# Expert weights fetched apart from their rows, the first projections freed from the small rows, and a new plan of the orders

**Trace summary.** The page is one execution under the profiler, slowest core; times in us unless marked ns, Lnnn a source line. Parts: engine busy times, 40 slices in busy tenths (PEclk is TensorE's granted clock), DMA queues, the critical chain, the costliest instruction groups (busy, mean ns, idle before and its releaser), DMA issues.

```text
span 1114.0 us, 25222 instructions
## 1 busy us (share of the span) xinstructions
PE 1047.4 (94%) x8956; PEld 815.4 (73%) x8956; DVE 742.7 (67%) x1787; ACT 645.3 (58%) x1397; POOL 294.7 (26%) x384
## 2 busy tenths in 40 slices
PE   4999999999999999999999998989889998999998
PEld 3777787776877667778565555888777877778897
DVE  2766778857877768776798896553475457766342
ACT  1443455565454874644666776654448786787653
POOL 0234342322232120332221124023330006412244
PEclk8999999999999999999998999999989999999999
DMA  7600000000000000000000003688955431000000
GB/s 268 196 1 1 1 21 1 21 1 11 3 2 10 12 11 1 11 2 1 11 21 2 12 23 120 200 264 282 324 188 186 149 108 41 11 11 2 11 11 11
DMA packets 43178, 71.40 MB, mean 64 GB/s; under 512 B 6768, under 2 KB 30384, under 8 KB 42800
## 3 DMA queue, kind: packets, MB, share of 16 engines
q1 hardware_dynamic: 41008, 65.59, 18.1%
q0 software_dynamic: 2048, 4.20, 1.2%
HBM read 60.39 MB, written 9.18 MB: 62 GB/s over the span
## 4 chain that ended last, share of the span: by engine, by line
PE 70%; DVE 11%; DMA 6%; issue 5%; POOL 4%; SPq 3%; ACT 2%; POOLq 0%; ACTq 0%; DVEq 0%
PE bank L1394 6%; PE bank L974 5%; PE bank L921 4%; PE bank L1262 4%; PE bank L905 4%; PE bank L1166 4%; PE bank L963 3%; DVE nm_sb L1990 3%; PE bank L1016 3%; PE bank L1131 3%; PE bank L1272 3%; PE bank L919 2%; PE bank L1110 2%; PE bank L1151 2%; DVE raw_sb L1825 2%
## 5 line engine op out<-in xcount | busy, mean ns | idle before, releaser
L1990 DVE TENSOR_REDUCE nm_sb<-bank 128x1 fp32r<-128x512 f32 x256 | 160.2, 682 | 36.5 <-PE bank L1131 36.3
L1594 ACT ACTIVATE pb_sb<-bank 128x512 f32<-128x512 f32 x256 | 138.9, 603 | 47.9 <-PE bank L1151 47.3
L2296 POOL TENSOR_TENSOR ps_sb<-pb_sb 128x512 f32<-128x512 f32 x64 | 82.5, 1291 | 183.7 <-ACT pb_sb L1479 97.0
L2259 POOL TENSOR_SCALAR rt_sb<-mv_sb 128x2 f32<-128x2 f32 (+1 forms) x64 | 12.3, 193 | 329.7 <-DVE mv_sb L2022 118.1
L1262 PE MATMUL bank<-xgT_sb,stream_sb 128*128 128x128 f32 x736 | 95.1, 281 | 3.7 <-ACT xgT_sb L1633 3.6
L2111 DVE SCALAR_TENSOR_TENSOR hb_sb<-bank,stream_sb,gl_sb 128x128 f32<-128x128 f32 x184 | 54.8, 345 | 65.3 <-ACT gl_sb L1642 65.3
L1479 ACT ACTIVATE pb_sb<-bank 128x512 f32<-128x512 f32 x128 | 69.6, 597 | 47.6 <-PE bank L963 46.8
L1825 DVE TENSOR_REDUCE raw_sb<-bank 128x2 f32<-128x512 f32 x128 | 81.5, 683 | 23.5 <-PE bank L932 23.0
L1262 PEld LDWEIGHTS bank<-xgT_sb,stream_sb 128*128 128x128 f32 x736 | 87.8, 194 | 8.7 <-issue 3.7
L1642 ACT ACTIVATE gl_sb<-bank,stream_sb 128x128 f32<-128x128 f32 x184 | 56.6, 364 | 48.4 <-PE bank L1262 46.7
L1394 PE MATMUL bank<-fw_sb,hb_sb 128*128 128x128 f32 x576 | 77.2, 277 | 0.3 <-DVE nm_sb L2183 0.3
(11 more groups left out here) (325 smaller groups left out, 2515.9 us busy)
## 6 DMA issues: line engine op xcount, KB each, us to landing
stream_sb<-in_experts SPq DMA_DIRECT2D x46, 772.0 KB
ctxT_sb<-in_ctxT SPq DMA_DIRECT2D x16, 256.0 KB, 2.7
slots_in<-on_sb SPq DMA_DIRECT2D x2, 1472.0 KB, 9.9
xg_sb<-slots_in SPq DMA_DIRECT2D x46, 64.0 KB
slots_out<-yt_sb SPq DMA_DIRECT2D x46, 64.0 KB
fw_sb<-in_fw SPq DMA_DIRECT2D x6, 384.0 KB
ctxN_sb<-in_ctxN SPq DMA_DIRECT2D x8, 256.0 KB, 2.6
x_sb<-in_x SPq DMA_DIRECT2D x8, 128.0 KB, 5.1
```

Source lines behind the costliest of these rows:

```text
L1594: f(pb2[:, n % 3, c, :], tile(("B.st", u, m_, c))[:, :], ACT.Exp, scale=SC2).then_inc(S["B_p"], 1)
L1990: v.tensor_reduce(nm[:, u % 2, n % 2, at:at + 1], tile(("B.score", u, n, c))[:, :], AX.X, ALU.max, negate=True).then_inc(S["B_mx"], 1)
L2296: g.tensor_tensor(ps0[:, q, :, :], pb[:, :, 0, :], pb[:, :, 1, :], ALU.add).then_inc(S["L_xb"], 1)
```

**Old kernel.**

| what | value |
|---|---|
| time, median of 3 runs (range) | 1115.32 us (1113.77 to 1121.84) |
| profiled execution, its span | 1115.82 us, 1114.0 us |
| busy: PE, DVE, ACT, POOL | 1047.4, 742.7, 645.3, 294.7 us |
| PE busy and granted clock, 10 to 20 us | 2.83 of 10 us, 0.87 |
| PE busy and granted clock, 20 to 30 us | 9.85 of 10 us, 0.79 |
| PE busy and granted clock, 690 to 700 us | 6.35 of 10 us, 0.83 |
| PE busy, 700 to 820 us | 109.76 of 120 us |
| DMA share, 680 to 720 and 720 to 800 us | 0.53, 0.88 |
| scatters of the first half begin, last one issued | 660.77 us, 683.80 us |
| chain that ended last, by engine | PE 70%, DVE 11%, DMA 6%, issue 5% |

**Reference program.**

```python
x = x + _L0_xattn_ref(_layernorm(x), ctx_2048, Wq, Wkv, null_kv, Wout, ln_scale, ln_bias)   # 16 heads of 64
x = x + _L0_ffn_ref(_layernorm(x), ...)
x = x + _L1_xattn_ref(_layernorm(x), ctx_2048, ...)      # depooling by a scan
x = x + _L1_ffn_ref(_layernorm(x), ...)
x = x + _L2_xattn_ref(_layernorm(x), ctx_2048, ...)      # 16 heads of 8
x = x + _L2_ffn_ref(_layernorm(x), ...)                  # 8 experts, the best 2 of a row
x = x + _L3_xattn_ref(ctx_2048, _layernorm(x), ...)      # 8 heads of 16
x = x + _L3_ffn_ref(_layernorm(x), ...)                  # 8 experts and a shared one

# _L2_ffn_ref, D = 128, F = 512, E = 8, K = 2
probs = softmax(x @ router_w.T)
token_probs, probs_idx = top_k(probs, 2)
for e in range(8):
    y = gelu(x @ wg_w[e].T + wg_b[e])
    h = y * (x @ w1_w[e].T + w1_b[e])
    out += (h @ w2_w[e].T + w2_b[e]) * gate[e]           # gate is 0 where e is not among the 2
```

**Patch.** The load of a chunk is split into two steps. `S.wts` loads the weights as soon as the routing indices of the half are there and the slot is free; `S.tile` loads the rows and alone waits for the scatters. The ten rows and `pli` are issued where they were, but count towards `w_bias`, so that the projections wait for `wq0` and `wk0` alone, while the step that reads the rows (`P.null`) waits for `bias0` as well. The planner's constants are set anew: durations of loads, the weights of the engines' steps (`LOAD`), `PULL`, the limit of activity below which its model takes the clock as slow (`QUIET`), and nearly all shifts.

```diff
-LOAD = {"PE": 2.5, "ACT": 2, "DVE": 0.8, "POOL": 2.5, "SP": 1.0}
+LOAD = {"PE": 2.4, "ACT": 1.8, "DVE": 1.3, "POOL": 2.6, "SP": 1.0}
...
-WINDOW, QUIET, BUSY = 3.413, 0.38, 0.77
-PULL, SWITCH, TURN = 0.017, 0.5, 0.15
+WINDOW, QUIET, BUSY = 3.413, 0.42, 0.77
+PULL, SWITCH, TURN = 0.01, 0.5, 0.15
...
-            put(("S.tile", a), SY, 5.6, ("R.put", h), ("A.fin", B - 1), ("M.out", a - NW, FG - 1))
-            put(("X.tr", a), PE, 0.22, ("S.tile", a), tiles=[(("X.tr", a), ("X.xT", a))])
+            put(("S.wts", a), SY, 5.3, ("R.slot", h), ("A.fin", B - 1), ("M.out", a - NW, FG - 1))
+            put(("S.tile", a), SY, 3.0, ("R.put", h), ("S.wts", a - 1), ("M.out", a - NW, FG - 1))
+            put(("X.tr", a), PE, 0.22, ("S.tile", a), ("S.wts", a), tiles=[(("X.tr", a), ("X.xT", a))])
...
-    put(("P.null",), DV, 2.5, ("S.second",))
+    put(("P.null",), DV, 2.5, ("S.second",), ("S.bias",))
...
             for n, c in ROWS:
-                sp.dma_start(r[n][:, :], t["row_" + n].broadcast_to([P, c])).then_inc(S["w_second"], 16)
-            sp.dma_start(pli[:, :, :], t["pl"].rearrange("p (a b) -> p a b", a=2)).then_inc(S["w_second"], 16)
+                sp.dma_start(r[n][:, :], t["row_" + n].broadcast_to([P, c])).then_inc(S["w_bias"], 16)
+            sp.dma_start(pli[:, :, :], t["pl"].rearrange("p (a b) -> p a b", a=2)).then_inc(S["w_bias"], 16)
...
-            def tile_in(a):
-                h, k = divmod(a, MT)
+            def slot_free(a):
                 if a >= NW:
                     sp.wait_ge(S["W_y"], FG * (a - NW + 1))
                 else:
                     sp.wait_ge(S["A_yx"], B)
                     sp.wait_ge(S["A_y"], B)
+
+            def weights_in(a):
+                h, k = divmod(a, MT)
+                slot_free(a)
                 if k == 0:
                     sp.wait_ge(S["R_idx"], h + 1)
+                e = sp.value_load(tab[0:1, h, k:k + 1], min_val=0, max_val=NE - 1)
+                sp.dma_start(stream[:, a % NW, :], t["experts"][bass.DynSlice(e, 1)].rearrange("e p f -> (e p) f"))\
+                  .then_inc(S[f"w_in{a % NW}"], 16)
+
+            def tile_in(a):
+                h, k = divmod(a, MT)
+                slot_free(a)
+                if k == 0:
                     sp.wait_ge(S[f"sc{h}"], 16 * 2 * HT)
-                e = sp.value_load(tab[0:1, h, k:k + 1], min_val=0, max_val=NE - 1)
                 sp.dma_start(xg[:, a % NW, :], t[f"xs{h}"][k * CHUNK:(k + 1) * CHUNK])\
                   .then_inc(S[f"w_in{a % NW}"], 16)
-                sp.dma_start(stream[:, a % NW, :], t["experts"][bass.DynSlice(e, 1)].rearrange("e p f -> (e p) f"))\
-                  .then_inc(S[f"w_in{a % NW}"], 16)
...
                 if u == q == 0:
-                    pe.wait_ge(S["w_second"], 16 * (len(SECOND) + len(ROWS) + 1))
+                    pe.wait_ge(S["w_second"], 16 * len(SECOND))
...
             def p_null():
-                dve.wait_ge(S["w_second"], 16 * (len(SECOND) + len(ROWS) + 1))
+                dve.wait_ge(S["w_second"], 16 * len(SECOND))
+                dve.wait_ge(S["w_bias"], 16 * (len(BIAS) + len(ROWS) + 1))
```

More of the change, by code:

```diff
@@ L75 @@
 HOP = {"PE": 0.25, "ACT": 0.2, "DVE": 0.2, "POOL": 0.2, "SP": 0.0}
-LOAD = {"PE": 2.5, "ACT": 2, "DVE": 0.8, "POOL": 2.5, "SP": 1.0}
-TRANSFER = {"S.tile": 3.1, "S.ctxT": 0.9, "S.ctxN": 0.9, "S.mask": 0.5, "S.last": 1.4, "S.later": 3.0, "S.fill": 10.0,
+LOAD = {"PE": 2.4, "ACT": 1.8, "DVE": 1.3, "POOL": 2.6, "SP": 1.0}
+TRANSFER = {"S.tile": 0.25, "S.wts": 2.85, "S.ctxT": 0.9, "S.ctxN": 0.9, "S.mask": 0.5, "S.last": 1.4, "S.later": 3.0, "S.fill": 10.0,
             "G.get": 0.5}
@@ new lines @@
+WINDOW, QUIET, BUSY = 3.413, 0.42, 0.77
+PULL, SWITCH, TURN = 0.01, 0.5, 0.15
+EARLIER = {"A.apply": -32.5, "A.exp": -25, "A.fin": -7, "A.hi": -4, "A.lo": -4, "A.mT": -114.5, "A.max": -7,
+           "A.min": -55, "A.nneg": -10, "A.null": 1.5, "A.nulp": 4, "A.oT": 8.5, "A.out": -1, "A.pn": 50.5,
+           "A.proj": 4, "A.ps": -68, "A.rm": -5.5, "A.rr": 76, "A.rs": 32.5, "A.score": -1, "A.sel": 2,
+           "A.stat": 46.5, "A.sum": 10, "A.tr": -36, "A.turn": 12.5, "A.val": -0.5, "A.value": 5.5, "A.vout": -85.5,
+           "A.xT": 29, "A.xb": -68.5, "A.yrs": -153, "A.ysb": 22, "A.yst": -29.5, "B.exp": 2.5, "B.fin": 23.5,
+           "B.hi": 1.5, "B.lo": -19.5, "B.mTr": -16.5, "B.max": 3.5, "B.oe": -39.5, "B.on": -28, "B.ont": 6,
+           "B.proj": 1, "B.qk": -14, "B.st": -5.5, "B.take": -2, "B.tb": -2.5, "B.tn": 4.5, "B.turn": 0.5,
+           "B.val": 1, "B.y": 15.5, "C.L1": -66.5, "C.L1f": -3.5, "C.apply": 2.5, "C.ext": -74.5, "C.ka": -56.5,
+           "C.kr": 8.5, "C.l1x": -86.5, "C.lb": 11.5, "C.lt": -124, "C.rs": 6.5, "C.sh": -44, "C.stat": -94,
+           "C.th": -51.5, "C.tr": 1, "C.v": 6.5, "C.v2": -2, "C.v2e": -32, "C.x2": 82.5, "C.xT": 2, "C.xb": 21,
+           "C.xf": 101, "C.xk": -44.5, "C.xp": 107, "D.bd": 6, "D.bds": -31.5, "D.dep": -2, "D.deps": -4,
+           "D.eq": -5.5, "D.gsel": 47.5, "D.hps": -5.5, "D.pb": -17, "D.pd": 8.5, "D.pdb": 20, "D.rp": -171.5,
+           "D.ss": 11, "F.acc": -140, "F.h": 74, "F.in": -34.5, "F.out": 56, "F.ty": 77.5, "F.wh": -23.5,
+           "F.wl": -125, "F.xh": -46, "F.xl": -148.5, "G.add": 39, "G.get": 155.5, "L.exp": 39, "L.fin": -29,
+           "L.hi": -65.5, "L.lo": -1, "L.mTr": -1, "L.max": -15, "L.oe": 47, "L.on": -36, "L.ont": -13, "L.proj": 40,
+           "L.score": -11, "L.spr": 14, "L.st": -103.5, "L.take": 50, "L.tb": 8, "L.tm": 37, "L.tn": -175.5,
+           "L.turn": 20, "L.val": -20.5, "L.y": 28.5, "M.gl": 24.5, "M.h": -21.5, "M.in": -36.5, "M.out": -1.5,
+           "N.apply": -0.5, "N.rs": 34.5, "N.stat": -4, "N.tr": 17, "N.v3": -143, "N.vt": -28.5, "N.xT": -9,
+           "N.xb": -102.5, "P.bias": -380, "P.casts": 55.5, "P.comb": -65, "P.copy": -58, "P.null": 20,
+           "P.scale": -48.5, "P.sums": -51.5, "R.acc": -31.5, "R.apply": 30, "R.bias": 32, "R.dl": -134.5,
+           "R.ex": 18, "R.gt": 23.5, "R.gts": -28.5, "R.lg": 19, "R.pos": 19.5, "R.put": 46.5, "R.rank": -235.5,
+           "R.rs": -89.5, "R.slot": 15, "R.stat": 4, "R.tr": 14.5, "R.xT": 12.5, "S.bias": 225, "S.brow": 176.5,
+           "S.ctxN": 22, "S.ctxT": 253.5, "S.fill": 220.5, "S.first": 196.5, "S.fourth": 137.5, "S.last": 284.5,
+           "S.later": 140.5, "S.lrow": 239, "S.mask": 204.5, "S.out": -26.5, "S.second": 163, "S.store": 158.5,
+           "S.third": 138, "S.tile": 147, "S.wts": 185.5, "X.tr": 28.5, "X.xT": 40, "Y.out": 33, "late": -108}
@@ L385, in loads @@
     put(("S.first",), SY, 9.0)
-    put(("S.second",), SY, 14.0)
-    put(("S.bias",), SY, 17.0)
+    put(("S.second",), SY, 12.0)
+    put(("S.bias",), SY, 19.0)
     put(("S.third",), SY, 26.0)
     put(("S.fourth",), SY, 36.0)
-    put(("P.null",), DV, 2.5, ("S.second",))
+    put(("P.null",), DV, 2.5, ("S.second",), ("S.bias",))
     put(("P.bias",), DV, 0.9, ("S.bias",), ("P.null",))
@@ L465, in longest_way_out @@
         s = of[n]
-        own = 1.0 if n[0] == "S.tile" else LOAD[s.engine] * s.us
+        own = 1.0 if n[0] in ("S.tile", "S.wts") else LOAD[s.engine] * s.us
         s.left = own + max((hop + of[after].left for after, hop in behind.get(n, ())), default=0.0)
@@ L858, in out @@
                   .then_inc(S[f"stored{p % 2}"], 16)
-            ready = {"S.ctxT": again_ctxT, "S.ctxN": again_ctxN, "S.brow": b_turn, "S.lrow": l_turn, "S.tile": tile_in, "S.store": store, "S.fill": fill,
+            ready = {"S.ctxT": again_ctxT, "S.ctxN": again_ctxN, "S.brow": b_turn, "S.lrow": l_turn, "S.wts": weights_in, "S.tile": tile_in, "S.store": store, "S.fill": fill,
                      "S.later": later, "S.mask": mask, "S.last": last, "S.out": out}
@@ L1769, in p_bias @@
             def p_bias():
-                dve.wait_ge(S["w_bias"], 16 * len(BIAS))
+                dve.wait_ge(S["w_bias"], 16 * (len(BIAS) + len(ROWS) + 1))
                 v.tensor_copy(bias0[:, :, :], w["bias0"][:, :].rearrange("p (k s) -> p k s", k=8)).then_inc(pre, 1)
@@ L2300, in a_xb @@
                     pool.wait_ge(S["x_in0"], 32)
-                    pool.wait_ge(S["w_second"], 16 * (len(SECOND) + len(ROWS) + 1))
+                    pool.wait_ge(S["w_bias"], 16 * (len(BIAS) + len(ROWS) + 1))
                 elif b == 1:
```

**Effect.** Change in run time: +1.7%.

The changed kernel takes 1136.11 us (median of 10 runs, 1127.84 to 1143.06), the kernel before 1115.65 us beside it: 1.0169 times as long, with a 95% interval of 1.0134 to 1.0204. The forecast was 1104 us, with a range of 1092 to 1116 us.

The account below looks back on a forecast made before the run. The prediction took TensorE, busy for 1047 of 1114 us, as the bound. From 1115 us it took 6 us at the start and 4 us in the expert stage, and 1 us for the clock: 1104 us, range 1092 to 1116 us.

Parts of the forecast that it names:

- the new orders may give or take some 5 us anywhere; I count nothing: Whole kernel: the replanned engine orders could gain or lose some 5 us anywhere; entered in the sum as nothing.
- I count 6 us: Kernel start: projections freed from the 7.3 us wait for small lengths; null keys waiting for the bias keep part; 6 us saved.
- I count 4 us: Expert stage: four chunks' weights loaded during the scattering, removing TensorE's waits for weights and easing later traffic; 4 us saved.
- The strongest way to the other side: Whole kernel: reordered lists' waits grow TensorE's 67 us idle by a quarter, 17 us, giving 1121 us; slower by over 1%: 0.07.

**Why the prediction was wrong.**

**The main cause: the new orders of the engines.** They made the kernel slower, by 1.7% (a ratio of 1.0169; the medians are 1136.11 us against 1115.65 us), and the edits of the loads took no part in it that shows. The two edits alone, in the orders of before, took 1115.94 us against 1116.62 us; the new orders alone, with the loads of before, took 1142.38 us. It is the order of what comes after 600 us: the old orders up to there and the new ones behind took 1145.13 us against 1116.35 us. The reverse, the new orders up to 600 us and the old ones behind, took 1131.91 us, but there TensorE stood 9.6 us just behind the switch for steps that the two halves had placed differently, so that run shows nothing either way.

**The step that failed: "the new orders may give or take some 5 us anywhere; I count nothing".** This term was mis-sized, and put at nothing without a reason: it measured about 26 us in the profiled runs (20.5 us between the medians). 18.6 us of it lie in the tail of attention 2, from 600 us to the first expert chunk (91.9 us before, 110.5 us after), and 7.4 us behind the last chunk (202.5 and 209.9 us). The two are separate: with the old orders up to the end of attention 2 the tail took 92.5 us, and the last stretch still 209.2 us.

**How the orders cost time.** Three things show in the rows, the first the largest in the profiled runs.

- The granted clock. TensorE ran the same 8956 matmuls, idled as long as before (65.9 and 66.6 us) and was busy for 26.7 us more. The mean clock of the profiled runs fell from 0.980 to 0.954; with the two levels 1.2 and 2.4 GHz that is 45 and 105 us at the lower one (twice 0.020 x 1114.0 and twice 0.046 x 1139.9). In the tail it fell from 0.93 to 0.74. From 690 to 710 us, at 0.50 to 0.63, a matmul of the attention's values took 572 ns, against 385 ns at clock 1.00 before, with no idle time ahead of it in either. The changed kernel against itself says the same: its runs range from a span of 1126.0 us at clock 0.975 to 1141.3 us at 0.954, with the same lists. The Trainium skill, "TensorE: Matmul & The Clock Gate", section "Terms", puts the penalty at the throttled time times the share of the clock taken away; for 60 us more at half speed that is an estimate of 30 us. The runs agree only in part: between those two runs of the changed kernel the rule gives an estimate of 24 us, and they differ by 15.3 us.
- Work in the wrong stage. The 46 expert chunks took 216.7 to 219.8 us from first to last, under both orders and with weights early or late, in every run but two: 226.5 us where the orders were switched at their start, and 223.0 us with matmuls added ahead of them. TensorE idled 14 to 24 us of it, and the stage was no longer with 1675 matmuls in it (216.7 us) than with 1612 (219.5 us), so some 60 other matmuls cost nothing there. The new orders put 58 fewer there (1612 for 1670) and 41 and 24 more into the stretches before and behind, where TensorE is the limit. At the mean spacing of those stretches before (84.29 us / 783 and 192.91 us / 1527) that is an estimate of 4 + 3 = 7 us.
- A late row. The new list of SyncE has the last transposed row of attention 2 behind seven weights of layer 3. With the new orders and the old loads TensorE stood 11.6 us for it; in the changed kernel, slower at that point, 1.2 us.

The clock is not all of it. At a clock of 0.974 to 0.976 seven runs of the kernel before had spans of 1111.0 to 1116.3 us, and the changed kernel's one run at 0.975 had 1126.0 us: some 10 to 15 us are not the clock's. That leaves the clock an estimate of 11 to 16 us of the 25.9 us in the profiled runs, and about half of the 20.5 us between the medians. The last two points come to some 8 us; the rest of what isn't the clock's has no row to name it.

What let the clock fall was not isolated. In the changed kernel's tail no wait of TensorE was longer than 1.2 us. The same list of TensorE with the old loads was granted 0.86 there in place of 0.74, so the order alone doesn't settle it. Adding 80 matmuls there raised the clock to 0.84 and shortened the busy time of the others from 104.5 to 96.2 us, but the added ones were busy for 41.4 us, and the tail took 29.8 us longer. Behind the chunks the case is firmer: the new order took 209.0 to 209.9 us at clock 0.96 to 0.97, 205.9 us in one run at 0.99, and the old one 202.5 to 204.2 us at 0.99 to 1.00.

**"I count 6 us" at the start,** for projections that no longer wait for the small lengths. The mechanism was right: they began at 11.53 us instead of 20.15 us, and by 100 us TensorE had been busy 4.2 us longer (88.32 for 84.12 us). Then the gain went: by 600 us the lead was 1.35 us (571.68 for 570.33 us) at an equal state of the work; what took it is open. In the old orders it is worth still less, since TensorE asks for the null keys after two steps of projections: 5.7 us of the 7.3 us wait came back under that name. The prediction saw that dependence and charged it 1 us.

**"I count 4 us" for expert weights loaded ahead of their rows.** The waits for weights went, 4.2 us of them, and the chunk stage took 219.5 us for 219.6 us, and 218.6 us with the two edits in the old orders. The waits that vanished from the list shortened nothing; in the new orders others grew in their place, those for the gated product from 1.1 to 7.5 us. Nor do the rows point to the loads as what set the pace: in that stage SyncE stood 99.2 us before and 105.5 us after for slots that TensorE had not yet freed. What fixes the length of the stage was not isolated.

**"The strongest way to the other side"** named the new plan, and 1121 us, by more idle time, and the prediction gave slower by over 1% a chance of 0.07. The plan it was; but the idle time stayed, and the loss sits in the busy time, where a count of idle time doesn't look.

**What to carry to other kernels.**

Judge a change of order by stage: cut both traces at the same milestones and compare length, matmul count and granted clock of each stretch, since a loss by the clock hides in busy time and leaves the waits as they were. Before a transfer is started earlier, look whether its stage would end earlier without the wait; here a stage that took some 219 us either way took back all of it. In a stage that TensorE doesn't limit, try to fill its slack with work from the crowded stages, and when a tuned schedule is planned anew with other constants, time the new schedule with the old code as a run of its own.

**What the runs showed of the hardware.**

TensorE was granted 1.2 GHz in stretches where it hardly waited: 0.55 from 680 to 710.5 us of the changed kernel, with 30.45 of 30.5 us busy, in matmuls that mostly have 32 rows or 32 columns.

```profile
680.00:710.50 30.50, 30.45 (x216) 17.10 (x217) 13.46 (x26) 16.84 (x35) 11.25 (x13) 0.55 0.19 58
```

Such matmuls don't bring it about by themselves: with the same list of TensorE and the old loads the clock was 1.00 from 680 to 690 us, with 9.57 of 10 us busy.

Added matmuls of 128x128 in fp32 (identity by identity) ran as two TensorE instructions each: 80 of them raised the count from 8956 to 9116, at a mean of 354 to 359 ns per instruction in that stretch.

Kernels whose lists are fixed still differ by 15 us from run to run, with the granted clock: the changed kernel's spans go from 1126.0 us at 0.975 to 1141.3 us at 0.954.
